# A bound on the index in the first layer's gathers, and a ring of gathered rows zeroed at the beginning

### What is the reference?

```python
h = jnp.maximum(_layernorm(x, axis=-1), 0.0)
# first layer: attention over the edges
node_att = softmax(h @ node_w, axis=0)
g = h @ edge_w
edge_att = softmax(where(adj > 0, g @ g.T, -9e15), axis=1)
x = x + (adj * (node_att * edge_att)) @ (h @ weight) + bias
# second layer: normalised sum over the edges
h = jnp.maximum(_layernorm(x, axis=-1), 0.0)
A_ = adj + I;  A_norm = A_ scaled by rsqrt of its row sums on both sides
x = x + relu((A_norm @ h) @ W)
```

### What does the change do?

The gathers of the first layer get `bounds_check=N - 1, oob_is_err=False`: an index above 4095 is skipped, and its place in the ring keeps what it held. ScalarE writes zeros to the whole ring once at the beginning, from a buffer that VectorE has zeroed, and GpSimd waits for that before its first gather. The row of zeros that is stored behind both tables now comes from the same buffer. The second layer's gathers stay as they are.

```diff
-        zrow = sb("zrow", [1, D])
...
         prod = sb("prod", [P, 2, D])
+        zrow = prod[0:1, 0, :]
...
-                sp.dma_start(tab[N:N + 1, :], zrow[:]).then_inc(zero_in, 16)
+                sp.dma_start(tab[N:N + 1, :], zrow).then_inc(zero_in, 16)
...
             g.wait_ge(zero_in, 32)
+            g.wait_ge(c_hj, 1)
...
-            def gather(t, table, sems):
+            def gather(t, table, sems, **bound):
                 for c in range(CH):
                     g.indirect_dma_start(out=HJ[:, t % SLOTS, c, :], out_offset=None, in_=table,
-                                         in_offset=bass.IndirectOffsetOnAxis(ap=NBR[:, t, c:c + 1], axis=0)).then_inc(sems[t % SLOTS], 16)
+                                         in_offset=bass.IndirectOffsetOnAxis(ap=NBR[:, t, c:c + 1], axis=0), **bound).then_inc(sems[t % SLOTS], 16)
...
-                gather(t, table0, gath)
+                gather(t, table0, gath, bounds_check=N - 1, oob_is_err=False)
...
-            V.memset(zrow[:], 0.0).then_inc(c_dve, 1)
+            V.memset(prod[:, 0, :], 0.0).then_inc(c_dve, 1)
...
             S_ = nc.scalar
+            a.wait_ge(c_dve, 1)
+            S_.copy(HJ[:].rearrange("p s c d -> p (s c) d"), prod[:, 0:1, :].broadcast_to([P, SLOTS * CH, D])).then_inc(c_hj, 1)
```

More of the change, by code:

```diff
@@ L189, in edge_path @@
         in_a = [sem(f"adj_in{i}") for i in range(ABUF)]
-        c_pool, c_dve = sem("pool_constants"), sem("dve_constants")
+        c_pool, c_dve, c_hj = sem("pool_constants"), sem("dve_constants"), sem("ring_zeroed")
         zero_in = sem("zero_rows_stored")
```

### What does the profiler show before the change?

One profiled execution on the slowest core, in us unless ns is written; L12 is line 12 of the kernel. 1 busy time (PEld: TensorE's weight loads), 2 busy tenths in 40 slices (PEclk: granted clock), 3 DMA queues, 4 the chain that ended last, 5 costly groups with the idle time before them and its releaser, 6 DMA issues.

```text
span 661.2 us, 8466 instructions
## 1 busy us (share of the span) xinstructions
PE 435.0 (66%) x2258; PEld 342.0 (52%) x2258; DVE 412.6 (62%) x1922; ACT 239.2 (36%) x436; POOL 370.1 (56%) x393
## 2 busy tenths in 40 slices
PE   2447886788888988788877871354554555545452
PEld 1335765577776877667766861233333334333341
DVE  3955445789999999989996762334443344433441
ACT  0695334555556566756652230011111111111111
POOL 0003333356667577756776306777777777777750
PEclk9969777789899999979988795556766576675667
DMA  8998455789999999999644214344444444444430
GB/s 263 418 375 325 168 175 174 238 254 339 348 349 342 324 328 351 322 354 340 221 128 113 73 49 128 105 121 122 120 121 129 121 122 121 121 128 120 123 103 34
DMA packets 41430, 135.74 MB, mean 205 GB/s; under 512 B 7714, under 2 KB 24996, under 8 KB 37284
## 3 DMA queue, kind: packets, MB, share of 16 engines
q1 hardware_dynamic: 18772, 80.62, 31.8%
q0 software_dynamic: 18432, 50.36, 28.7%
q10 hardware_dynamic: 4176, 4.19, 1.8%
HBM read 122.55 MB, written 12.58 MB: 204 GB/s over the span
## 4 chain that ended last, share of the span: by engine, by line
DVE 28%; POOL 27%; PE 24%; issue 14%; ACT 4%; DMA 1%; POOLq 0%; ACTq 0%; DVEq 0%
POOL HJ L273 27%; PE z L873 8%; DVE DG L451 4%; PE code L828 4%; DVE prod L421 4%; PE o L818 3%; PE o L883 3%; PE by_row L818 3%; DVE C L332 1%; DVE st L309 1%; DVE W L336 1%; DVE W L328 1%; ACT junk L680 1%; DVE prod L428 1%; PE by_row L859 1%
## 5 line engine op out<-in xcount | busy, mean ns | idle before, releaser
L273 POOL DMA_INDIRECT HJ<-h_rows,NBR x384 | 368.7, 960 | 261.7 <-DVE NBR L408 121.7
L654 DVE TENSOR_REDUCE prod<-HJ 128x256 f32<-128x1280 f32 x32 | 75.1, 2348 | 146.2 <-DMA HJ<-h_rows,NBR 146.2
L680 ACT ACTIVATE junk<-A 128x2048 bf16<-128x2048 f32 x64 | 121.8, 1903 | 1.0
L873 PEld LDWEIGHTS z<-DG,HJ 128*128 128x128 f32 x768 | 95.7, 201 | 1.9
L873 PE MATMUL z<-DG,HJ 128*128 128x128 f32 x768 | 95.6, 284 | 0.0
L828 PE MATMUL code<-A,POW 128*128 128x256 bf16 x512 | 75.7, 308 | 0.0
L421 DVE CUSTOM_DVE_ANT_0 prod<-G,HJ 128x256 f32<-128x256 f32 x160 | 66.0, 414 | 0.0
L828 PEld LDWEIGHTS code<-A,POW 128*128 128x128 bf16 x512 | 52.1, 107 | 18.0 <-issue 1.5
L935 PE MATMUL g_rows<-HJ,RT 128*128 128x256 f32 x32 | 18.5, 678 | 62.8 <-DMA HJ<-h_rows,NBR 62.8
L935 PE MATMUL lists<-HJ,RT 128*128 128x256 f32 x32 | 18.5, 679 | 60.3 <-DMA HJ<-h_rows,NBR 60.3
L935 PEld LDWEIGHTS g_rows<-HJ,RT 128*128 128x128 f32 x32 | 7.6, 296 | 73.2 <-DMA HJ<-h_rows,NBR 73.2
(11 more groups left out here) (147 smaller groups left out, 787.1 us busy)
## 6 DMA issues: line engine op xcount, KB each, us to landing
A<-in_adj_dram SPq DMA_DIRECT2D x32, 2048.0 KB, 11.4
HJ<-h_rows,NBR POOLq DMA_INDIRECT x384, 3.4
X<-in_x_dram SPq DMA_DIRECT2D x4, 1024.0 KB, 11.1
h_rows<-G SPq DMA_DIRECT2D x4, 1024.0 KB, 8.2
out_dram<-junk SPq DMA_DIRECT2D x32, 128.0 KB, 2.4
h_rows<-G ACTq DMA_DIRECT2D x3, 1024.0 KB, 4.8
h_rows<-G ACTq DMA_DIRECT2D x1, 768.0 KB, 3.7
EW<-in_L_gnn_edge_w_dram SPq DMA_DIRECT2D x1, 256.0 KB, 2.8
```

The source lines that it names most:

```text
L273: g.indirect_dma_start(out=HJ[:, t % SLOTS, c, :], out_offset=None, in_=table, in_offset=bass.IndirectOffsetOnAxis(ap=NBR[:, t, c:c + 1], ...
L654: ysum.by(V.tensor_reduce(YD[:, t % 2, :], HJ[:, t % SLOTS, 0:KD, :].rearrange("p k d -> p d k"), AX.X, ALU.add))
L680: checked.by(S_.activation(junk[:], A[:, t % ABUF, j * (N // 2):(j + 1) * (N // 2)], ACT.Square, accum_out=SQ[:, t, j:j + 1]))
L873: mm = MM(bZ[:, d * P:(d + 1) * P], HJ[:, t % SLOTS, c, d * P:(d + 1) * P], DG[:, t % 2, c, :], start=c == 0, stop=c == CH - 1)
```

### What were the times without the change?

| | before |
|---|---|
| median of 3 runs | 662.77 us |
| the profiled execution's own time | 663.03 us |
| span of its trace | 661.2 us |
| VectorE busy | 412.6 us (62%) |
| TensorE busy | 435.0 us (66%) |
| GpSimd busy | 370.1 us (56%) |
| ScalarE busy | 239.2 us (36%) |
| chain that ended last, largest shares | VectorE 28%, GpSimd 27%, TensorE 24% |

### What was expected?

The prediction took VectorE to bound the first layer's steady part and GpSimd's gathers the second layer; removed rows, zeroing and test within GpSimd's wait each added 0, so no change: 663.5 us, range 658 to 674.

### Faster or slower?

Change in run time: -0.43%.

| | before | after |
|---|---|---|
| median, 26 runs each | 663.17 us (660.93 to 664.55) | 659.91 us (655.74 to 665.38) |
| ratio to before, 95% interval | | 0.9957 (0.9941 to 0.9973) |
| profiled execution's own time / span | 663.03 / 661.2 us | 658.94 / 657.2 us |
| mean granted clock of TensorE | 0.788 | 0.802 |
| bytes of the gathers' DMA queue | 50.36 MB | 42.22 MB |

The kernel is 0.43% faster, and its runs scatter more: 9.6 us from the fastest to the slowest, against 3.6 us.

A forecast was written before the change was run, and what follows sets the result against it.

The forecast's parts named there:

- The steady part: First layer's steady stretch: VectorE sets the pace, busy 37.15 of 40 us; a tile takes 8.70 us.
- the gathers' traffic: First layer: about a third of the rows removed, landing earlier than 7.7 us; nothing ended on that landing, counted 0.
- The cost of the index test: In each of the first layer's 192 gathers: priced by no row, disappears in GpSimd's wait up to 0.20 us per gather.
- The zeroing: At the beginning: one ScalarE copy of 9216 elements per partition, about 8.6 us, ending near 11 us in idle time: 0.
- the sum: Whole kernel: removed traffic, the unchanged second layer and the zeroing each count 0; no change forecast, 663.5 us.
- a cost of the test: First layer, strongest other side: 0.3 us per gather, 9.3 us per tile, near 680 us; slower by over 0.3% got 0.32.
- what the change removed: First layer: about a third of the gathered rows, so less DMA traffic and an earlier landing; counted 0.
- the steady part's limit: First layer: VectorE sets the pace; GpSimd waits 0.20 us per gather for its list of neighbours.
- A small gain from a shifted clock at the end of the layer: End of the first layer: a shifted TensorE clock could bring a small gain; no size and no chance of its own.
- a gain of over 0.3%: Whole kernel: the outcome faster by over 0.3%, chance 0.17, against 0.51 for within 0.3%.

### Why was the prediction wrong?

**The main cause.** The changed kernel is 0.43% faster (659.91 us against 663.17 us, ratio 0.9957, 0.9941 to 0.9973) because TensorE is granted its higher clock for more of the last iterations of the first layer. Of the lead of 4.2 us that the traced execution has there, 3.2 us arise over three tiles: their products on the chain took 18.72 us before and 15.37 us after, and the granted clock from 340 to 390 us rose from 0.83 to 0.93. It is not one execution alone: the mean clock over the whole span was 0.795 over the 28 recorded executions of the changed kernel, and 0.785 to 0.788 in each of the four later series of the kernel before. The main evidence comes from holding the clock up: with filler products that keep TensorE busy in those iterations, the kernel before takes 657.65 us and the changed kernel 657.71 us. The change's gain is gone there, and the filler alone gives the kernel before at least about as much (ratio 0.9933, 0.9910 to 0.9956).

**What was right.** The steady part did not move between the two traces: 23 tiles gave 0.04 us, though the gathers' traffic fell by 8.14 MB, their rows landed after 5.2 us in place of 7.7 us, and each gather took 0.05 us more of GpSimd. The cost of the index test was expected to disappear in GpSimd's wait of 0.20 us per gather; it is 0.05 us and does. The zeroing was expected to take 8.6 us in ScalarE's idle time; it took 7.87 us and a table load of 1.28 us that was not foreseen, with 5.13 us to spare, and the kernel with the zeroing alone measured 1.0008 (0.9989 to 1.0028) of the kernel before. That the measured time lies inside the stated range of 658 to 674 us is no merit of the sum: the range was drawn for a cost of the test, and the time moved to its other end.

**The step that failed.** The sum set every term to zero and forecast no change, since nothing waited for what the change removed. It applied the steady part's limit to the whole layer and gave TensorE's clock in the last iterations no term. Those iterations have another limit: no adjacency tile is left to code, TensorE's products lie on the chain by turns with VectorE's work, and TensorE stood still for 1.77 to 2.61 us ahead of three groups of them. A small gain from a shifted clock at the end of the layer was named, but only as an aside with no size, and a gain of over 0.3% got a chance of 0.17. The trace of the kernel before showed that 6.6 us hung on the clock there: three groups of products that take 4.04 us each at the higher clock took 18.72 us together.

The Trainium skill ("TensorE: Matmul & The Clock Gate", HAM oscillation — how this bites in real kernels) says that waits between bursts of products let the gate fall, so that the next burst starts at half rate. The traces agree in part. In the kernel before, the products behind one wait of 2.61 us were slow from their first on (366.64 us: 4.50 us for 24 products), those behind the other started at full rate and slowed down within the weighted sum (4.30 us); in the changed kernel the weighted sum behind a wait of 2.62 us took 2.68 us, and the one behind 2.75 us took 4.19 us. With 0.81 us of waiting in the filled kernel it took 2.68 us. The same page (Part 1: The HAM clock gate) says that the gate's windows do not restart with the kernel, and that the same kernel meets them differently from run to run. Two traces fit that: the kernel before and the kernel with a useless VectorE reduction put in after 338 us run the same program up to there, and from 280 to 285 us they were granted 0.66 and 1.00.

**The gain is not bound to what the change does.** A useless VectorE reduction of 1.75 us ahead of the last iterations of the kernel before gave 660.99 us against 663.10 us, ratio 0.9961 (0.9937 to 0.9984). In the one trace of it the last iterations ran like those of the changed kernel: the weighted sums of tiles 25 to 28 took 3.74, 2.68, 4.25 and 2.68 us, against 3.80, 2.68, 4.19 and 2.68 us. So the gain depends on how the last iterations fall on the stretches of low clock, and a shift by added work can bring about as much. But 1.94 us of that trace's lead arose ahead of the added work, in a program that is still the same, and are not its doing.

**The steady part is not free of the clock either.** Over the eleven traces of these kernels tiles 3 to 26 took from 195.3 us (one memset per gather, granted clock 0.98 from 140 to 340 us) to 201.2 us (two memsets per gather, 0.94), and without these two from 196.8 to 198.0 us. In the kernel before VectorE waited 1.57 us for TensorE's codes in a stretch that was granted 0.66. That the two traces compared here differ by only 0.04 us over these tiles is partly luck.

**What stays open.** Which part of the change moves the last iterations is not settled. With the test but without any skipped row the kernel had a median of 658.78 us against 661.73 us, and the end of the layer took 48.2 us in its trace, as with the change (48.4 us; 51.5 us before). This speaks for the test, but its runs scatter from 653.36 to 666.22 us and the means do not tell it from no change. A gather cycle of 1.30 us in place of 1.25 us without the test was not reached: an empty GpSimd instruction and one or two small memsets per gather all left it at 1.25 us, and the time as it was. The lead of 1.0 us that the changed kernel's trace already has at tile 3 is not explained; over the eight traces of kernels without the test this tile's exponential started between 149.8 and 152.0 us (150.4 us in the changed kernel), so chance may be enough for it, though the three traces with the test all lie early, at 149.6 to 150.4 us.

### What carries over to other kernels?

Where an engine limits the steady part, look apart at the few iterations in which the pipeline drains: there TensorE may wait and lose its clock, and the same 24 products then took 4.50 us in place of 2.68 us here. A gain or loss of some tenths of a per cent from a change that touches nothing on the chain can be such a shift of alignment; hold the clock up with filler products in both kernels, and see whether the difference survives. Here the filler itself made the kernel before 0.67% faster and the changed kernel 0.56%.

### What did the runs show of the hardware?

- A bound on the index costs an indirect DMA of 128 rows 0.05 us on GpSimd (0.946 to 0.998 us with nothing skipped, 1.002 us with a third skipped). Skipping rows shortens nothing there: the bytes of the queue fall from 50.36 to 42.22 MB, the packets stay 18432. It brings the landing from 7.8 us after issue (the test, nothing skipped) to 5.2 us.
- The 0.30 us between two gathers hold an empty instruction or two memsets of 128x1 without a longer cycle: 1.25 us in each case.
- ScalarE's copy ahead of its first square root brought a second table load of 1.28 us. The Trainium skill ("ScalarE: Activation LUTs", What ACT_TABLE_LOAD costs) gives about 1283 ns for the load itself; the trace agrees.
- The reduction of 128x1536 on VectorE took 1.75 us, and the kernel that holds it ran 0.39% faster than the one without it.
